# Attention of a fused adaLN block: far transposes after the next scores, side jobs at other heads, blocks split 2 + 3, and the last normalisation on VectorE

## The edit

HEAD becomes 2: of five blocks, two go through the first bank and three through the second. After a step with a group of values or a tail job, the far tail is transposed in the next step, behind its first scores (and multiplied by VectorE behind the next far maximum); in other steps it keeps its place, now ahead of `fill(s, 4)` in each case. The near normalised tile is transposed at head 14, early in the step, in place of head 13; VectorE computes the softmax factors at head 0 in place of head 1. For the last pair, VectorE computes the two roots and the normalised tiles itself, with GpSimd only adding the bias, and the check of the softmax sums (`worst`) is transposed into `s_ps` earlier.

```diff
--- before.py
+++ after.py
@@ -682,7 +682,7 @@
                 return s // NH, s % NH
 
 
-            HEAD = 3
+            HEAD = 2
 
             turn_no, tail_no = {}, {}
 
@@ -694,11 +694,6 @@
 
             def has_tail(side, s):
                 return blocks(tile_of(s // NH, side)) > HEAD
-
-            def next_unit(side, s):
-                next_turn("unit", side, s)
-                if has_tail(side, s):
-                    next_tail("unit", side, s)
 
             def group_after(s):
 
@@ -708,7 +703,8 @@
                     return NEAR, s // HG - 1
                 return None
 
-            HEAD_JOBS = {1: ("back", FAR), 3: ("back", NEAR), 13: ("n_turn", NEAR)}
+            HEAD_JOBS = {1: ("back", FAR), 3: ("back", NEAR)}
+            EARLY_JOBS = {14: ("n_turn", NEAR)}
             TAIL_JOBS = {5: ("y_turn", NEAR), 7: ("project", FAR), 9: ("project", NEAR), 11: ("n_turn", FAR),
                          13: ("linear", FAR), 15: ("linear", NEAR)}
 
@@ -717,20 +713,35 @@
                 p, h = step_of(s)
                 return table[h] + (p - 1,) if p > 0 and h in table else None
 
+            def far_tail_late(s):
+
+                return group_after(s) is not None or job_after(s, TAIL_JOBS) is not None
+
             for s in range(NSTEP):
                 if s > 0:
-                    next_unit(NEAR, s - 1)
+                    if far_tail_late(s - 1):
+                        next_tail("unit", FAR, s - 1)
+                    next_turn("unit", NEAR, s - 1)
+                    if has_tail(NEAR, s - 1):
+                        next_tail("unit", NEAR, s - 1)
+                if job_after(s, EARLY_JOBS):
+                    next_turn(*job_after(s, EARLY_JOBS))
                 if group_after(s):
                     next_tail("group", *group_after(s))
                 if job_after(s, HEAD_JOBS):
                     next_turn(*job_after(s, HEAD_JOBS))
+                next_turn("unit", FAR, s)
                 if job_after(s, TAIL_JOBS):
                     next_tail(*job_after(s, TAIL_JOBS))
-                next_unit(FAR, s)
-            next_unit(NEAR, NSTEP - 1)
+                if not far_tail_late(s):
+                    next_tail("unit", FAR, s)
+            next_tail("unit", FAR, NSTEP - 1)
+            next_turn("unit", NEAR, NSTEP - 1)
+            if has_tail(NEAR, NSTEP - 1):
+                next_tail("unit", NEAR, NSTEP - 1)
             for side in (FAR, NEAR):
                 next_tail("group", side, NSTEP // HG - 1)
-            for kind, side in HEAD_JOBS.values():
+            for kind, side in list(HEAD_JOBS.values()) + list(EARLY_JOBS.values()):
                 next_turn(kind, side, NPAIR - 1)
             for kind, side in TAIL_JOBS.values():
                 next_tail(kind, side, NPAIR - 1)
@@ -990,11 +1001,19 @@
                             u = s // QH
                             pe.wait_ge(q_loaded[u % 2], 16 * 2 * len(PAIRS) * (u // 2 + 1))
                         fill(s, 0)
-                        if s > 0:
+                        if s > 0 and far_tail_late(s - 1):
+                            turn_tail(FAR, s - 1)
                             turn(NEAR, s - 1)
+                            fill(s, 1)
                             turn_tail(NEAR, s - 1)
-                        fill(s, 1)
+                        else:
+                            if s > 0:
+                                turn(NEAR, s - 1)
+                                turn_tail(NEAR, s - 1)
+                            fill(s, 1)
                         fill(s, 2)
+                        if job_after(s, EARLY_JOBS):
+                            head_job(*job_after(s, EARLY_JOBS))
                         if group_after(s):
                             values(*group_after(s), 0)
                         fill(s, 3)
@@ -1003,15 +1022,12 @@
                         turn(FAR, s)
                         if group_after(s):
                             values(*group_after(s), 1)
-                            fill(s, 4)
+                        if job_after(s, TAIL_JOBS):
+                            tail_job(*job_after(s, TAIL_JOBS))
+                        if not far_tail_late(s):
                             turn_tail(FAR, s)
-                        elif job_after(s, TAIL_JOBS):
-                            tail_job(*job_after(s, TAIL_JOBS))
-                            fill(s, 4)
-                            turn_tail(FAR, s)
-                        else:
-                            turn_tail(FAR, s)
-                            fill(s, 4)
+                        fill(s, 4)
+                    turn_tail(FAR, NSTEP - 1)
                     pe.wait_ge(exp_done, PER * NSTEP)
                     turn(NEAR, NSTEP - 1)
                     turn_tail(NEAR, NSTEP - 1)
@@ -1021,11 +1037,14 @@
                     for h in range(NH):
                         if h in HEAD_JOBS:
                             head_job(*HEAD_JOBS[h], NPAIR - 1)
+                        if h in EARLY_JOBS:
+                            head_job(*EARLY_JOBS[h], NPAIR - 1)
                         if h in TAIL_JOBS:
                             tail_job(*TAIL_JOBS[h], NPAIR - 1)
-                    pe.wait_ge(worst_done, 1)
-                    pe.wait_ge(turn_free, len(turn_no))
-                    nc.tensor.transpose(t_ps[0:1, 0:P], worst_row[:], ident[:]).then_inc(worst_turned, 1)
+                        if h == 9:
+
+                            pe.wait_ge(worst_done, 1)
+                            nc.tensor.transpose(s_ps[0:1, 0, 0:P], worst_row[:], ident[:]).then_inc(worst_turned, 1)
 
                 @block.scalar
                 def _(act):
@@ -1077,7 +1096,7 @@
                             chained(nc.gpsimd.tensor_scalar(y, w, three_halves[:, 0:1], y, ALU.add, ALU.mult))
 
                     chained(nc.gpsimd.memset(three_halves[:], 1.5))
-                    for p in range(NPAIR):
+                    for p in range(NPAIR - 1):
                         for side in (FAR, NEAR):
                             pool.wait_ge(stats_done, 2 * p + side + 1)
                             inverse_root(side)
@@ -1086,6 +1105,10 @@
                                                     ALU.subtract, ALU.mult).then_inc(norm_ready, 1)
                             pool.wait_ge(norm_ready, 2 * p + side + 1)
                             nc.gpsimd.tensor_tensor(x2, x2, f_bias[:], ALU.add).then_inc(bias_added, 1)
+                    for side in (FAR, NEAR):
+                        pool.wait_ge(norm_ready, 2 * (NPAIR - 1) + side + 1)
+                        x2 = xb[:, (NPAIR - 1) % 2, side, :]
+                        nc.gpsimd.tensor_tensor(x2, x2, f_bias[:], ALU.add).then_inc(bias_added, 1)
 
                 smalls = [0]
 
@@ -1183,8 +1206,6 @@
 
                     def head_job(kind, side, p):
                         if kind == "back":
-                            if side == FAR:
-                                factors(p)
                             finish(side, p)
                         else:
                             copy_n(side, p)
@@ -1199,6 +1220,17 @@
                         else:
                             result(side, p)
 
+                    def inverse_root(side):
+
+                        v, half, y, w = (b[:, side:side + 1] for b in (var_e, var_h, rstd, root_t))
+                        serial(nc.vector.tensor_scalar(v, mv2[:, side, 1:2], EPS, None, ALU.add))
+                        serial(nc.vector.tensor_scalar(half, v, -0.5, None, ALU.mult))
+                        serial(nc.vector.tensor_scalar(y.bitcast(mybir.dt.int32), v.bitcast(mybir.dt.int32),
+                                                       -0.5, 1597463007.0, ALU.mult, ALU.add))
+                        for _ in range(4):
+                            serial(nc.vector.scalar_tensor_tensor(w, y, half, y, ALU.mult, ALU.mult))
+                            serial(nc.vector.scalar_tensor_tensor(y, w, 1.5, y, ALU.add, ALU.mult))
+
                     def row_sums(h, p):
                         if h in (8, 10):
                             spread((h - 8) // 2, p)
@@ -1211,12 +1243,18 @@
                     for s in range(NSTEP):
                         maximum(FAR, s)
                         if s > 0:
+                            if far_tail_late(s - 1):
+                                decay_tail(FAR, s - 1)
                             decay(NEAR, s - 1)
                             decay_tail(NEAR, s - 1)
                         maximum(NEAR, s)
                         p, h = step_of(s)
                         if p > 0:
+                            if h == 0:
+                                factors(p - 1)
                             row_sums(h, p - 1)
+                        if job_after(s, EARLY_JOBS):
+                            head_job(*job_after(s, EARLY_JOBS))
                         if job_after(s, HEAD_JOBS):
                             head_job(*job_after(s, HEAD_JOBS))
                         decay(FAR, s)
```

(29 more changed lines are left out.)

## What the kernel has to compute

```python
h = _layernorm(x) * (1 + ca) + sa
q, k, v = jnp.split(h @ W_attn, 3, axis=-1)           # 16 heads of 16
att = jnp.einsum('bhqd,bhkd->bhqk', q, k) * (1.0 / math.sqrt(hd))
att = jnp.where(causal, att, -jnp.inf)
att = jax.nn.softmax(att, axis=-1)
att = att * decay_weight_matrix(T)                     # zero from 512 keys back
y = jnp.einsum('bhqk,bhkd->bhqd', att, v)
x = x + ga * (y @ W_proj)
h = _layernorm(x) * (1 + cb) + sb
x = x + gb * (h @ (W + up_aux @ lora_up @ lora_down @ down_aux).T + b)
```

## The kernel as it stood

| | before |
|---|---|
| time, median of 3 runs | 1460.86 us (1460.83 to 1461.68) |
| the profiled execution's own time | 1462.86 us |
| its span | 1460.6 us |
| ScalarE (ACT) busy | 1289.9 us, 88% |
| TensorE (PE) busy | 1260.3 us, 86% |
| VectorE (DVE) busy | 936.9 us, 64% |
| GpSimd (POOL) busy | 203.1 us, 14% |
| mean granted clock of TensorE | 0.972 of full speed |

### Its profile

One profiled execution on the slowest core, in us unless ns is written; L12 is line 12 of the kernel. 1 busy time (PEld: TensorE's weight loads), 2 busy tenths in 40 slices (PEclk: granted clock), 3 DMA queues, 4 the chain that ended last, 5 costly groups with the idle time before them and its releaser, 6 DMA issues.

```text
span 1460.6 us, 28808 instructions
## 1 busy us (share of the span) xinstructions
PE 1260.3 (86%) x11067; PEld 747.5 (51%) x11067; DVE 936.9 (64%) x2058; ACT 1289.9 (88%) x2628; POOL 203.1 (14%) x429
## 2 busy tenths in 40 slices
PE   7995488999999999989998999999998988888773
PEld 5552245555555555555555555555555554444442
DVE  4853366766776767777676767767767766655552
ACT  2543499999999999999999999999999999999990
POOL 0322000020202020201111020202020111102022
PEclk9997699999999999999999999999999999999995
DMA  4797400000000000000100000010000010000000
GB/s 144 240 309 270 132 12 12 19 11 23 14 26 19 26 20 27 20 26 20 27 20 18 18 15 23 19 27 19 27 16 27 16 27 16 20 17 11 21 4 13
DMA packets 94448, 64.63 MB, mean 44 GB/s; under 512 B 59595, under 2 KB 89570, under 8 KB 94306
## 3 DMA queue, kind: packets, MB, share of 16 engines
q1 hardware_dynamic: 94306, 62.75, 14.3%
HBM read 41.74 MB, written 20.97 MB: 43 GB/s over the span
## 4 chain that ended last, share of the span: by engine, by line
PE 39%; DVE 19%; ACT 19%; issue 5%; POOL 1%; ACTq 0%; DVEq 0%
PE fast_s_ps L866 14%; ACT fast_s_ps L1052 10%; ACT fast_probs L1052 9%; PE fast_t_ps L923 8%; DVE fast_negmax L1107 6%; PE fast_t_ps L892 6%; PE fast_t_ps L908 6%; DVE fast_probsT L1126 5%; PE fast_t_ps L952 4%; DVE fast_probsT L1116 3%; DVE fast_xb L1182 1%; DVE fast_y_sb L1145 1%; DVE fast_xb L1159 1%; DVE fast_tT L1152 1%; DVE fast_tT L1176 1%
## 5 line engine op out<-in xcount | busy, mean ns | idle before, releaser
L1052 ACT ACTIVATE fast_s_ps<-fast_s_ps,fast_negmax 128x1024 f32<-128x1024 f32 (+4 forms) x768 | 789.5, 1032 | 8.6 <-PE fast_s_ps L866 8.1
L866 PE MATMUL fast_s_ps<-k_stack,fast_q_stack 96*128 96x512 bf16 (+3 forms) x2448 | 667.9, 353 | 94.4 <-ACT fast_probs L1052 60.2
L1052 ACT ACTIVATE fast_probs<-fast_s_ps,fast_negmax 128x640 f32<-128x640 f32 (+7 forms) x512 | 433.8, 847 | 21.4 <-DVE fast_negmax L1107 16.3
L1116 DVE TENSOR_TENSOR fast_probsT<-fast_t_ps,fast_dec_c 128x384 f32<-128x384 f32 (+2 forms) x512 | 276.7, 540 | 221.2 <-PE fast_t_ps L892 221.1
L866 PEld LDWEIGHTS fast_s_ps<-k_stack,fast_q_stack 96*128 96x128 bf16 x2448 | 208.9, 98 | 337.2 <-ACT fast_probs L1052 112.8
L1107 DVE TENSOR_REDUCE fast_negmax<-fast_s_ps 128x1 f32<-128x512 f32 (+3 forms) x512 | 337.4, 659 | 38.3 <-PE fast_s_ps L875 26.1
L892 PE MATMUL fast_t_ps<-ident,fast_probs 128*128 128x128 f32 x1488 | 251.0, 275 | 28.0 <-DVE fast_y_sb L1145 19.4
L1126 DVE TENSOR_TENSOR fast_probsT<-fast_t_ps,fast_dec_c 128x256 f32<-128x256 f32 x464 | 192.5, 415 | 114.7 <-PE fast_t_ps L908 114.7
L892 PEld LDWEIGHTS fast_t_ps<-ident,fast_probs 128*128 128x128 f32 x1488 | 177.1, 141 | 78.0 <-DVE fast_y_sb L1145 26.5
L908 PE MATMUL fast_t_ps<-ident,fast_probs 128*128 128x128 f32 x912 | 195.5, 295 | 20.1 <-DVE fast_tT L1152 6.4
L923 PE MATMUL fast_t_ps<-fast_probsT,fast_vals 128*16 128x128 f32 x4800 | 179.7, 275 | 9.0 <-DVE fast_probsT L1126 4.5
(11 more groups left out here) (110 smaller groups left out, 723.5 us busy)
## 6 DMA issues: line engine op xcount, KB each, us to landing
parts_d<-part SPq DMA_DIRECT2D x24, 512.0 KB, 4.2
k_stack<-parts_d SPq DMA_DIRECT2D x96, 128.0 KB, 3.0
fast_q_stack<-parts_d SPq DMA_DIRECT2D x384, 32.0 KB, 2.1
fast_vals<-v_d SPq DMA_DIRECT2D x36, 128.0 KB, 2.5
xs<-x_dram SPq DMA_DIRECT2D x8, 512.0 KB, 6.5
v_d<-w SPq DMA_DIRECT2D x8, 512.0 KB, 5.5
fast_xb<-x_dram SPq DMA_DIRECT2D x32, 128.0 KB, 2.1
out_dram<-fast_xb SPq DMA_DIRECT2D x32, 128.0 KB, 1.9
```

What stands on the lines that cost most here:

```text
L866: return nc.tensor.matmul(s_ps[:, n % SLOTS, at:at + w], q, k_stack[:, h, k0:k0 + w], start=True, stop=stop)
L1052: nc.scalar.activation(dst, src, ACT.Exp, bias=negmax[:, p % 2, side, h:h + 1], scale=-1.0, accum_out=sums[:, p % 2, side, h, c:c + 1]).th ...
L1116: nc.vector.tensor_tensor(probsT[:, turned(side, s), 0:n, :], t_ps[:, 0:P * n].rearrange("p (b q) -> p b q", q=P), dec_c[:, WIN - nb:WIN - ...
```

## Forecast, written ahead of the run

The prediction took ScalarE's exponentials to set the loop's pace, with their waits as the time to be had. From 1460.9 us it took 10 us in the loop and 4.5 us behind it, giving 1446.4 us, range 1431 to 1459.

## On the chip

The edit saved 1.7% of the run time.

| | before | after |
|---|---|---|
| time, median | 1461.27 us (1460.83 to 1462.53) | 1436.78 us (1434.77 to 1437.05) |
| span of the profiled execution | 1460.6 us | 1434.7 us |
| first exponential of the steps to the end of the last one | 1260.1 us | 1239.6 us |
| first transposes behind the loop to the last addition's end | 28.5 us | 23.8 us |

The ratio is 0.9828, with a 95% interval of 0.9811 to 0.9845: 24.5 us faster. Of the 25.9 us that the span lost, 20.5 us lie in the 256 steps (which begin at 165.3 us in the kernel before, not at about 200) and 4.6 us behind them.

What follows compares the result with a forecast made beforehand.

Steps and rivals of the forecast that it cites:

- ScalarE's exponentials set the pace, and a late far maximum holds them up: In the loop: the time to be had is ScalarE's waits, 16.3 us for maxima and 7.8 us for scores.
- The waits before: In the loop before: 4.71 us for a step without a job, about 5.0 with a group or job.
- Head 13 would give back half of its loss: At head 13, with two jobs and 0.90 us idle: half its loss back, within 0.65 us net per pair.
- Other steps would give back 0.3 us, in some of them, and lose part of it at the near maximum: In the loop: 0.3 us back in some steps, part of the wait moving; with head 13, 10 us over 15 pairs.
- the counterweight: On VectorE: two three-block tails and a near head between far and near maximum, moving part of the wait there.
- its slower case: In the loop: 0.1 us net loss in some 150 steps, 0.3 at 15 head 0 steps; 1475.9 us; slower 0.12.
- Behind the loop: After the loop: roots and normalised tiles on VectorE end near 1443.2, later far linear layer costs about 1 us; 4.5 gained.

## Review

### Why the prediction was right in direction and too small in size

The main cause of the 24.5 us is the new place of the far tail's transposes: behind the next step's first scores, on TensorE, and behind the next far maximum, on VectorE. With that alone the kernel took 1435.1 us against 1463.3 before; with that alone undone in the changed kernel it took 1465.2. Beside it stand a second gain, from the moved jobs (the near tile's transposes from head 13 to head 14, the softmax factors from head 1 to head 0), and a loss of nearly the same size as the main gain, from the split 2 + 3: alone it took the kernel from 1461.8 to 1486.2 us, and without it the changed kernel took 1412.9. The 256 steps, with the parts put in one after the other, took 1260.1 us before, 1234.0 with the late far tails, 1217.6 with the moved jobs too (the changed kernel with 3 + 2), and 1239.6 with the split as well.

**ScalarE's exponentials set the pace, and a late far maximum holds them up: right.** This is head 13 of the kernel before, from VectorE's last job to the next far exponential (start us, us, engine, line, operation; idle before in brackets):

```profile
862.32 0.42 DVE L1182 TENSOR_TENSOR fast_xb<-fast_xb,fast_t_ps 128x256 f32<-128x256 f32 x1 [0.31 <-PE fast_t_ps L952]
...
862.80 0.44 PE L908 MATMUL fast_t_ps<-ident,fast_probs 128*128 128x128 f32 x2 [0.30 <-DVE fast_xb L1182]
...
863.07 0.38 PE L866 MATMUL fast_s_ps<-k_stack,fast_q_stack 96*128 96x512 bf16 x1
...
863.27 0.42 DVE L1126 TENSOR_TENSOR fast_probsT<-fast_t_ps,fast_dec_c 128x256 f32<-128x256 f32 x1 [0.53 <-PE fast_t_ps L908]
863.29 0.22 PE L875 MATMUL fast_s_ps<-causal,ident_b 128*128 128x128 bf16 x1
...
863.61 0.68 DVE L1107 TENSOR_REDUCE fast_negmax<-fast_s_ps 128x1 f32<-128x512 f32 x1
...
864.33 0.79 ACT L1052 ACTIVATE fast_probs<-fast_s_ps,fast_negmax 128x640 f32<-128x640 f32 x1 [0.90 <-DVE fast_negmax L1107]
```

The far tail's transposes wait until VectorE has emptied the second bank (862.32 to 862.74). The next far scores, which need no bank of that pair, stand behind these transposes in TensorE's queue and are complete with the mask at 863.51. The far maximum stands behind the tail's multiplication in VectorE's queue (863.27 to 863.69) and starts at 863.61. So the far tail is ahead of the maximum on both engines, and the change takes it away on both. The Trainium skill, on the page "PSUM — Partial Sum Buffer", section "PSUM bank collisions raise a hardware error", says that the hardware does not arbitrate when two engines access one bank, and that such accesses are to be guarded by semaphores. This kernel guards its banks in that way, and here the guard left TensorE idle for 0.30 us ahead of the tail; no run here shows accesses without a guard.

**The waits before: two readings of steps were not exact.** The step of 4.71 us (809.79 to 814.50) that was taken as one without a job is head 3, which carries the near tile's first side job:

```profile
811.17 0.60 PE L934 MATMUL fast_t_ps<-ident,fast_yT_sb 128*128 128x128 f32 x4
...
811.82 0.42 DVE L1145 TENSOR_TENSOR fast_y_sb<-fast_t_ps,fast_factor 128x256 f32<-128x256 f32 x1 [0.67 <-PE fast_t_ps L934]
```

As the length of an unhindered step, 4.71 us holds all the same: most heads take 4.70 to 4.72 us with late far tails alone. And "about 5.0 us for steps with a group or a job" holds for the steps with a group of values, most of which took 4.88 to 4.96 us; heads 5, 7, 9, 11 and 15, with a job that goes through the second bank, took 4.71 to 4.80.

**Head 13 would give back half of its loss: too little.** Over an unhindered step of 4.71 us it lost 1.0 us (5.74) in the example, so half is 0.5 us. Two jobs there used both banks. Moving one of them, alone, brought the head from 5.78 to 4.82 us and the kernel from 1463.3 to 1448.7 us; in the changed kernel that move is worth about 10 us. The two measures are not added to the main gain, since both changes remove part of head 13's loss: late far tails alone brought it to 5.38. With the whole change head 13 gave back 0.8 us a pair, 13.1 us in all.

**Other steps would give back 0.3 us, in some of them, and lose part of it at the near maximum: the mis-sized step.** Together the prediction put the loop at 10 us gained; it was 20.5, which is two gains of 26.1 us (late far tails) and 16.4 us (moved jobs) less a loss of 22.0 us (the split). With late far tails alone, most steps with a group of values gave back about 0.2 us each, without a job having been moved. What the prediction had named as the counterweight (two three-block tails between the far and the near maximum) was given a price only in its slower case; it is 22.0 us, on average 0.10 us for each of the 216 steps (of 256) whose far tail is late. Head 0, which was expected to suffer from the softmax factors put there, became shorter, from 4.95 to 4.83 us. The counterweight's chain, at head 11 in the kernel after:

```profile
995.13 0.55 DVE L1149 TENSOR_TENSOR fast_probsT<-fast_t_ps,fast_dec_c 128x384 f32<-128x384 f32 x1
...
995.73 0.55 PE L919 MATMUL fast_t_ps<-ident,fast_probs 128*128 128x128 f32 x3 [0.20 <-DVE fast_probsT L1149]
...
996.32 0.56 DVE L1149 TENSOR_TENSOR fast_probsT<-fast_t_ps,fast_dec_c 128x384 f32<-128x384 f32 x1 [0.31 <-PE fast_t_ps L919]
...
996.79 0.68 DVE L1130 TENSOR_REDUCE fast_negmax<-fast_s_ps 128x1 f32<-128x512 f32 x1
...
997.51 0.90 ACT L1071 ACTIVATE fast_probs<-fast_s_ps,fast_negmax 128x768 f32<-128x768 f32 x1 [0.26 <-DVE fast_negmax L1130]
```

And the same head with late far tails and blocks 3 + 2 (the kernel before with that one change):

```profile
985.55 0.41 DVE L1137 TENSOR_TENSOR fast_probsT<-fast_t_ps,fast_dec_c 128x256 f32<-128x256 f32 x1
...
986.02 0.44 PE L916 MATMUL fast_t_ps<-ident,fast_probs 128*128 128x128 f32 x2
...
986.50 0.42 DVE L1137 TENSOR_TENSOR fast_probsT<-fast_t_ps,fast_dec_c 128x256 f32<-128x256 f32 x1
...
986.84 0.68 DVE L1118 TENSOR_REDUCE fast_negmax<-fast_s_ps 128x1 f32<-128x512 f32 x1
...
987.58 1.15 ACT L1063 ACTIVATE fast_probs<-fast_s_ps,fast_negmax 128x768 f32<-128x768 f32 x1
```

Far tail off the bank, near tail into it, near tail off it, then the near maximum: 2.34 us to the maximum's end with three blocks, 1.97 us with two, and only the first makes ScalarE wait (0.26 us). A tile's two multiplications take the same time together either way; what grew is the part of it on the chain. A three-block multiplication took 0.55 us and a two-block one 0.41. The Trainium skill gives `(N+151)/0.96` ns for an fp32 tensor_tensor addition on the page "VectorE: DVE Perf Modes", section "The TRN2 errata — SBUF-src ops pay a fixed extra latency per instruction". The estimates by it, 557 ns for 384 columns and 424 ns for 256, are within 4% of these rows, which are multiplications with one operand in PSUM.

**Behind the loop: right.** The prediction had 4.5 us for roots and normalised tiles on VectorE, less the time for the later far linear layer; its own terms (the second tile ready at 1443.2 in place of 1448.4 us, and about 1 us given back) make 4.2. The trace has 28.5 us before and 23.8 after from the first transposes behind the loop to the last addition, 4.6 us. A root's eleven instructions took 2.3 us on VectorE, where the prediction had 2.5 and named no row for it, and a normalised tile 0.41, with 0.45 forecast; the stretch from the second tile's end to the last addition's end grew by 0.8 us. No run changed this part alone, but from the end of the last exponential to the end of the execution it was 34.3 to 35.2 us in the four kernels with the last roots on GpSimd, and 28.9 to 30.4 us in the four with them on VectorE.

**What stays open.** Late far tails change the order on TensorE and on VectorE at once, and no run parted the two. The factors at head 0 were not run by themselves either, so the 16.4 us of the moved jobs are those of two moves: head 1, where the factors were, took 5.43 us in pairs 1 to 7 with late far tails alone and 4.91 with the moved jobs as well, which fits them, but is not shown.

### What to carry to other kernels

Work that no bank holds up (the next scores) belongs in the queue ahead of work that waits for a bank to be emptied; that order alone was worth 1.9% here (1435.1 us against 1463.3), with the same instructions on every engine. Where a row of blocks goes through two banks that other jobs share, the shorter share belonged here in the bank whose handoffs stand ahead of the pacing engine's next input: moving one block into that bank cost 1.7% (1486.2 us against 1461.8). A change of several parts that comes out faster can hold a part that costs as much as the net gain, so it is worth putting each part back once.

### What the runs showed of the hardware

A wait of ScalarE costs more than the time that the profile lists for it. Behind each exponential ScalarE reads out the accumulated sum of its row. Exponentials and these reads in the kernel before, at the ends of heads 10 and 11:

```profile
1006.26 0.89 ACT L1052 ACTIVATE fast_s_ps<-fast_s_ps,fast_negmax 128x768 f32<-128x768 f32 x1
1007.05 0.22 ACT L1052 ACTIVATION_READ_ACCUMULATOR fast_s_ps<-fast_s_ps,fast_negmax 128x1 f32 x1
1007.47 0.79 ACT L1052 ACTIVATE fast_probs<-fast_s_ps,fast_negmax 128x640 f32<-128x640 f32 x1 [0.20 <-DVE fast_negmax L1107]
...
1011.30 0.88 ACT L1052 ACTIVATE fast_s_ps<-fast_s_ps,fast_negmax 128x768 f32<-128x768 f32 x1
1012.09 0.22 ACT L1052 ACTIVATION_READ_ACCUMULATOR fast_s_ps<-fast_s_ps,fast_negmax 128x1 f32 x1
1012.18 0.81 ACT L1052 ACTIVATE fast_probs<-fast_s_ps,fast_negmax 128x640 f32<-128x640 f32 x1
```

Unhindered, the next exponential starts 0.09 us after the read begins and overlaps it; with a wait it starts 0.42 us after, so 0.33 us are lost where 0.20 are listed. Over the steps, the listed waits of the kernel before were 24.1 us (in 200 to 1424 us), and the kernel with late far tails, moved jobs and 3 + 2 still took 42.5 us less for its steps (1260.1 against 1217.6). And recorded busy time can grow as waits vanish: an exponential of 1024 columns is recorded mostly with about 1.09 us before and up to 1.47 us in that fastest kernel, while the next starts 1.09 us later in both. From that kernel:

```profile
979.19 1.37 ACT L1071 ACTIVATE fast_s_ps<-fast_s_ps,fast_negmax 128x1024 f32<-128x1024 f32 x1
...
980.28 1.18 ACT L1071 ACTIVATE fast_probs<-fast_s_ps,fast_negmax 128x768 f32<-128x768 f32 x1
```

The distance from start to start is the measure here, neither busy time nor listed idle time.
